# Softmax of layer 3 with its scan tile laid out head by head, and the table sums of the dense part on VectorE

### What is the reference?

```python
def _L2_gnn_ref(x, edge_index, dist_weight, W0, W1):
    ...
    side_embed = jax.ops.segment_sum(w[:, None] * x[col], row, num_segments=n)
    bi_embed = x * side_embed
    return side_embed @ W0.T + bi_embed @ W1.T

def _L3_gnn_ref(h, r_feat, edge_feat, edge_index, ...):
    ...
    kv_input = jnp.concatenate([edge_feat, r_feat, h[dst], h[src]], -1)
    k = _mlp(kv_input, hk_w1, hk_b1, hk_g, hk_beta, hk_w2, hk_b2).reshape(-1, NH, dh)
    ...
    q = _mlp(h, hq_w1, hq_b1, hq_g, hq_beta, hq_w2, hq_b2).reshape(-1, NH, dh)
    logits = (q[dst] * k).sum(-1) / np.sqrt(dh)
    seg_max = jax.ops.segment_max(logits, dst, num_segments=n)
    ex = jnp.exp(logits - seg_max[dst])
    denom = jax.ops.segment_sum(ex, dst, num_segments=n)
    ...
```

### What was edited?

In `softmax_3` the tile M is stored head by head (each head's 1,760 values side by side) and no longer with the four heads interleaved; the instructions and their number stay. The join of chunk 1 goes ahead of the scans of chunk 2. In `mix_2` the two additions of the tables move from GpSimd into VectorE's program, one at the head of its step and one behind the product of the step. TensorE's last product of the query (`ps_o`) goes from the head of its step to the end, its operand `qT` gets two buffers, and VectorE's reading of it goes from the end of its step to the head. A bias buffer shares memory with `tsum`.

```diff
 def mix_2
-        q1, qT = st.sb("q1", [P, 2, 2, D]), st.sb("qT", [P, 2, P])
+        q1, qT = st.sb("q1", [P, 2, 2, D]), st.sb("qT", [P, 2, 2, P])
...
+        bk = tsum[:, 1, 1, :]
...
-            @block.gpsimd
-            def _(pool):
-                for j in range(HT):
-                    arrived(pool, tab_in, j, GS)
-                    a = tab[:, j % 2]
-                    nc.gpsimd.tensor_tensor(a[:, 0:2], a[:, 0:2], a[:, 2:4], ALU.add).then_inc(part_ready, 1)
-                    after(pool, part_ready, j)
-                    after(pool, side_ready, j, 2)
-                    nc.gpsimd.tensor_tensor(tsum[:, j % 2], a[:, 0], a[:, 1], ALU.add).then_inc(tsum_ready, 1)
-
             @block.tensor
...
                 for s in range(1, HT + 9):
-                    j = s - 8
-                    if 0 <= j < HT:
-                        after(pe, qT_ready, j)
-                        after(pe, q_kept, j, 1)
-                        for u in range(2):
-                            t = pe.matmul(ps_o[:, u * GO:(u + 1) * GO], qT[:, u, :], wq2[:], start=True, stop=True)
-                        t.then_inc(q_done, 1)
...
                         t.then_inc(mixed, 1)
+                    j = s - 8
+                    if 0 <= j < HT:
+                        after(pe, qT_ready, j)
+                        after(pe, q_kept, j, 1)
+                        for u in range(2):
+                            t = pe.matmul(ps_o[:, u * GO:(u + 1) * GO], qT[:, j % 2, u, :], wq2[:], start=True, stop=True)
+                        t.then_inc(q_done, 1)
...
             @block.scalar
...
-                        after(act, q_done, j, 1)
-                        nc.scalar.activation(qT[:], ps_q[:, 0:2 * P].rearrange("p (u e) -> p u e", u=2), ACT.Relu,
+                        after(act, q_done, j, 2)
+                        nc.scalar.activation(qT[:, j % 2], ps_q[:, 0:2 * P].rearrange("p (u e) -> p u e", u=2), ACT.Relu,
...
             @block.vector
...
+                def add_pairs(j):
+                    arrived(dve, tab_in, j, GS)
+                    a = tab[:, j % 2]
+                    nc.vector.tensor_tensor(a[:, 0:2], a[:, 0:2], a[:, 2:4], ALU.add).then_inc(part_ready, 1)
+
+                def add_tables(j):
+                    a = tab[:, j % 2]
+                    after(dve, part_ready, j)
+                    after(dve, side_ready, j, 2)
+                    nc.vector.tensor_tensor(tsum[:, j % 2], a[:, 0], a[:, 1], ALU.add).then_inc(tsum_ready, 1)
+
+                add_pairs(0)
+                add_tables(0)
                 for s in range(1, HT + 10):
+                    if s < HT:
+                        add_pairs(s)
+                    j = s - 9
+                    if 0 <= j < HT:
+                        after(dve, q_done, j)
+                        nc.vector.scalar_tensor_tensor(
...
                         nc.vector.tensor_tensor(side[:, 1], side[:, 0], h2[:, j % 3], ALU.mult).then_inc(bi_ready, 1)
+                    if s < HT:
+                        add_tables(s)
...
 def softmax_3
-            return M[:, c % 2, :].rearrange("p (e h) -> p e h", h=HQ)
+            return M[:, c % 2, :].rearrange("p (h e) -> p e h", h=HQ)
...
                 join(0)
+                join(1)
                 scans(2)
-                join(1)
                 scans(3)
```

More of the change, by code:

```diff
@@ L1570, in mix_2 @@
         w01, wp, wq2 = st.sb("w01", [P, 2, D]), st.sb("wp", [P, 5 * D]), st.sb("wq2", [P, GO])
-        bq, bq2, bk = st.sb("bq", [P, D]), st.sb("bq2", [P, GO]), st.sb("bk", [P, D])
+        bq, bq2 = st.sb("bq", [P, D]), st.sb("bq2", [P, GO])
         cols, mean = st.sb("cols", [P, 2]), st.sb("mean", [P, 6])
@@ L1599, in mix_2 @@
               (bq[:], ins["L3_brow"][2 * D:3 * D].partition_broadcast(P)), (bq2[:, 0:D], ins["L3_brow"][3 * D:4 * D].partition_broadcast(P)),
-              (bk[:], ins["L3_kvrow"][0:D].partition_broadcast(P)), (cols[:], ins["L3_qcols"])]
+              (bk, ins["L3_kvrow"][0:D].partition_broadcast(P)), (cols[:], ins["L3_qcols"])]
         NWL = 16 * len(WL)
@@ L1757, in heads @@
                     return x.rearrange("p (h e) -> p h e", e=DH3)
-                fold.link(nc.vector.tensor_tensor(junk[:, 0, :], wq2[:, 0:D], bk[:], ALU.mult))
+                fold.link(nc.vector.tensor_tensor(junk[:, 0, :], wq2[:, 0:D], bk, ALU.mult))
                 fold.link(nc.vector.tensor_reduce(wq2[:, D:GO], heads(junk[:, 0, :]), AX, ALU.add))
-                fold.link(nc.vector.tensor_tensor(junk[:, 1, :], bq2[:, 0:D], bk[:], ALU.mult))
+                fold.link(nc.vector.tensor_tensor(junk[:, 1, :], bq2[:, 0:D], bk, ALU.mult))
                 fold.link(nc.vector.tensor_reduce(bq2[:, D:GO], heads(junk[:, 1, :]), AX, ALU.add))
@@ L1770, in _ @@
                 fold.end()
-                for s in range(1, HT + 10):
+                def add_pairs(j):
[9 more added lines that the diff above has]
+                add_tables(0)
+                for s in range(1, HT + 10):
+                    if s < HT:
[4 more added lines that the diff above has]
+                        nc.vector.scalar_tensor_tensor(
+                            out=kvq[:, j * 2 * KQ:(j + 1) * 2 * KQ].rearrange("p (w c) -> p w c", w=2)[:, :, 0:GO],
+                            in0=ps_o[:, 0:2 * GO].rearrange("p (w d) -> p w d", w=2), scalar=float(DH3) ** -0.5,
+                            in1=bq2[:].unsqueeze(1).broadcast_to([P, 2, GO]), op0=ALU.mult, op1=ALU.add).then_inc(q_kept, 1)
                     j = s - 4
@@ L1844, in _ @@
                         t.then_inc(qvar_ready, 1)
[L1845 to L1851, removed]
 G3 = 2
```

### What does the profiler show before the change?

How to read it: one execution, slowest core, us unless ns; L and a number is a source line. 1 busy time by engine, 2 the same in 40 slices (tenths; PEclk the granted TensorE clock), 3 DMA queues, 4 the chain that set the end, 5 groups by cost and what they waited for, 6 DMA issues and landing times. The chain is left out here.

```text
span 14248.6 us, 262806 instructions
## 1 busy us (share of the span) xinstructions
PE 9778.3 (69%) x50542; PEld 8212.0 (58%) x50543; DVE 9408.0 (66%) x33123; ACT 4372.9 (31%) x11434; POOL 9271.1 (65%) x8716
## 2 busy tenths in 40 slices
PE   3566665698777775444444454569999999990897
PEld 1555555545666665344444444457777777770786
DVE  4667677766555555555555555568777778788898
ACT  2111111242000000211111111246666666661673
POOL 2777777203777775688888888537777777771113
PEclk9888888897555555666666666789999999995998
DMA  5444444254333333555555555545555555551995
GB/s 185 124 127 129 128 128 128 83 202 158 106 107 107 104 107 101 83 70 70 70 70 70 69 70 70 115 134 145 146 145 145 145 145 146 145 146 54 248 239 141
DMA packets 2084145, 1747.51 MB, mean 123 GB/s; under 512 B 655256, under 2 KB 1809529, under 8 KB 2069371
## 3 DMA queue, kind: packets, MB, share of 16 engines
q0 software_dynamic: 485696, 722.14, 25.3%
q1 hardware_dynamic: 1534906, 965.68, 24.2%
q10 hardware_dynamic: 63360, 57.70, 1.4%
HBM read 1280.80 MB, written 525.27 MB: 127 GB/s over the span
## 5 line engine op out<-in xcount | busy, mean ns | idle before, releaser
L1465 POOL DMA_INDIRECT scratch_side<-e_sums,e_index x1760 | 2771.9, 1575 | 549.1 <-issue 524.9
L1182 POOL DMA_INDIRECT e_msg<-scratch_hw,e_gidx x1760 | 1676.1, 952 | 1322.5 <-ACT e_gidx L1220 786.5
L580 POOL DMA_INDIRECT e_kv<-scratch_kv,e_gidx x1760 | 1734.3, 985 | 690.2 <-issue 510.3
L1960 POOL DMA_INDIRECT e_skv<-scratch_skv,e_gidx x1760 | 1751.8, 995 | 647.7 <-issue 546.9
L1480 PE MATMUL e_ps_j<-e_same,e_collect 128*128 128x128 f32 x3520 | 896.4, 435 | 1795.2 <-DVE e_same L1531 1795.2
L1480 PEld LDWEIGHTS e_ps_j<-e_same,e_collect 128*128 128x128 f32 x3520 | 767.3, 321 | 1915.1 <-DVE e_same L1531 1673.1
L1997 PE MATMUL e_ps_h<-l_kvq,e_spread 128*128 x3520 | 1508.1, 510 | 106.7 <-issue 60.5
L1210 PE MATMUL e_ps_a<-e_msg,e_collect 128*128 128x128 f32 x3520 | 904.0, 438 | 650.3 <-issue 358.4
L614 PE MATMUL e_ps_a<-e_vals,e_collect 128*128 128x152 f32 x3520 | 666.5, 340 | 890.6 <-DVE e_vals L701 887.4
L1210 PEld LDWEIGHTS e_ps_a<-e_msg,e_collect 128*128 128x128 f32 x3520 | 785.3, 328 | 685.1 <-issue 393.6
L614 PEld LDWEIGHTS e_ps_a<-e_vals,e_collect 128*128 128x128 f32 x3520 | 552.9, 217 | 1003.4 <-issue 523.9
(11 more groups left out here) (334 smaller groups left out, 23275.0 us busy)
## 6 DMA issues: line engine op xcount, KB each, us to landing
e_srow<-scratch_srcrow SPq DMA_DIRECT2D x440, 256.0 KB, 3.4
scratch_v<-e_vo SPq DMA_DIRECT2D x440, 256.0 KB
s_vin<-scratch_v SPq DMA_DIRECT2D x440, 256.0 KB, 4.2
scratch_hw<-m_hw SPq DMA_DIRECT2D x98, 1024.0 KB, 4.2
e_attr<-scratch_attr SPq DMA_DIRECT2D x1760, 34.0 KB
scratch_attr<-in_attr SPq DMA_DIRECT2D x68, 832.0 KB
e_dlr<-scratch_dlrow SPq DMA_DIRECT2D x440, 128.0 KB, 3.2
e_dlr<-scratch_dlrow ACTq DMA_DIRECT2D x440, 128.0 KB, 3.1
```

The source lines that it names most:

```text
L580: pool.indirect_dma_start(out=kv[:, b % KB, u, :], out_offset=None, in_=dram.kv, in_offset=bass.IndirectOffsetOnAxis(ap=gidx[:, b // KB, b ...
L1182: pool.indirect_dma_start(out=msg[:, b % KB, u, :], out_offset=None, in_=dram.hw, in_offset=bass.IndirectOffsetOnAxis(ap=gidx[:, b // KB, ...
L1465: pool.indirect_dma_start(out=dram.side[u], out_offset=bass.IndirectOffsetOnAxis(ap=index[:, b % KB, u:u + 1], axis=0), in_=sums[:, b % KB ...
L1960: pool.indirect_dma_start(out=skv[:, b % B3, u, :], out_offset=None, in_=dram.skv, in_offset=bass.IndirectOffsetOnAxis(ap=gidx[:, b // B3, ...
```

### How long did it take before?

| | before |
|---|---|
| time, median of 3 | 14250.11 us (14238.89 to 14253.34) |
| the profiled execution: its time / its span | 14250.64 us / 14248.6 us |
| busy: PE, DVE, ACT, POOL | 69%, 66%, 31%, 65% |
| mean granted TensorE clock | 0.784 of full speed |
| dense part of layer 3, first to last instruction | about 9086 to 9522 us of the span |
| in 9141 to 9502 us: PE, DVE, ACT, POOL busy | 233.6, 217.1, 136.1, 79.3 us of 361 us |
| softmax, first load to last store issued | about 12850 to 13188 us |

### Faster or slower?

About level: a run takes 0.33% less time than it did.

| | before | after |
|---|---|---|
| time, median of 8 | 14251.73 us | 14199.72 us |
| ratio | | 0.9967, 95% interval 0.9956 to 0.9977 |
| the profiled execution: its time / its span | 14250.64 / 14248.6 us | 14200.15 / 14198.4 us |
| dense part: first table load issued to start of the last `kvq` write | 434.9 us | 413.3 us |
| softmax: its first load to the first load of `s_vin` | 372.2 us | 346.4 us |

The kernel became 0.33% faster, 52 us by the medians. It was forecast to be 112 us faster, and the time lies just above the range. Of the 50.2 us by which the spans differ, 21.6 lie in the dense part, 25.8 in the softmax and its store, and 2.8 elsewhere.

A forecast was written before the change was run, and what follows sets the result against it. The prediction took a loop through three engines to pace the dense part and VectorE to be the softmax's path; 65 + 16 + 43 - 4 - 8 = 112 us gave 14,138 us, range 14,085 to 14,195.

The forecast's parts named there:

- The loop: Dense part: opening the loop through TensorE, VectorE and ScalarE was to gain 65 of VectorE's 105.9 us of waiting.
- the loop that the forecast had named: Dense part: from TensorE's step end to the query read at VectorE's head, through the product and the transposes back.
- Hold and additions cancel: Dense part: 58 us less on the normalising instruction without GpSimd, 59 us more for the additions on VectorE.
- The second join first: Softmax: with the second join ahead, one of three exposures to GpSimd's subtraction was to go, 16 us less.
- The layout: Softmax: head-wise joins at 2.0 us instead of 3.34 save 43 us; slower subtractions give back 4 and 8 us.

### Why was the prediction wrong?

**What the measured gain is.** The kernel became 52 us faster (ratio 0.9967), where 112 were forecast. The dense part gave 21.6 us (65 forecast) and the softmax 25.8 (47 forecast). In the softmax the head-wise layout is the whole gain: with the interleaved tile put back, that stage took 371.8 us, with the head-wise one 346.4, and before the change 372.2. In the dense part either half of the change alone gives a gain, and both together give less than the better one: against 434.9 us before, the stage took 399.0 with the two additions on VectorE alone, 417.2 with the new place of the query product and its reading alone, and 413.3 with both. The additions' move is the main cause of the gain there (35.9 us by itself), and the new order on top of it costs 14 us.

**The loop, forecast at 65 us: this step failed.** The forecast said that TensorE's wait for the query's reading (137 us) and VectorE's wait behind it (105.9 us) would go, and that a new loop, through the query's reading, VectorE's product and the transposes, would take back 40 of the 105.9 us. The 40 us was an allowance: the loop's instructions were not added up. The waits did go, but the stage gained 21.6 us, so about 84 of the 105.9 came back. The loop that sets the step has an edge that the forecast did not see: TensorE's projection of one pair may only overwrite its tile in PSUM (the memory that TensorE writes to) when VectorE has read the pair before, and that read stood late in VectorE's step. With the query product moved behind the projection, the loop reads: query product, `kvq` write, VectorE's step as far as that read (3.5 us), projection, mixing (the product with layer 2's weights) and query product (3.8 us), and the hand-overs between them: 7.45 us. The timeline of the changed kernel shows one turn, from one `kvq` write to the next:

```profile
9285.62 0.46 DVE L1782 SCALAR_TENSOR_TENSOR l_kvq<-m_ps_o,m_bq 128x288 f32<-128x288 f32 x1 [4.49 <-PE m_ps_o L1689]
...
9288.70 0.41 DVE L1840 TENSOR_TENSOR m_q<-m_ps_p,m_bq 128x256 f32<-128x256 f32 x1
...
9289.25 1.10 PE L1673 MATMUL m_ps_kv<-m_wp,m_hT 128*128 128x512 f32 x2 [1.04 <-DVE m_q L1840]
...
9292.38 0.66 PE L1689 MATMUL m_ps_o<-m_wq,m_qT 128*128 128x144 f32 x4
...
9293.08 0.46 DVE L1782 SCALAR_TENSOR_TENSOR l_kvq<-m_ps_o,m_bq 128x288 f32<-128x288 f32 x1 [2.81 <-PE m_ps_o L1689]
```

With the additions back on GpSimd and the new order kept, the shortest steps took 7.11 us: the smaller addition, 0.42 us, stands in this loop. Before the change the same read was never waited for, because TensorE began its step only when VectorE had ended its own. Two more things lay behind it. ScalarE waited for a store that SyncE issues last in its step (36.3 us in the changed kernel), and TensorE, waiting in mid-step, got 1.2 GHz for a part of every second or third step (mean granted clock 0.93, and 0.90 before the change), which made it 9.14 us instead of 7.45. With the read moved to the head the full-speed step fell to 6.17 us, but the store and the clock ate most of it (403.9 us). With the store moved alone nothing changed (413.9 us). With both, the steps took 6.18 us at a granted clock of 1.00, and the stage 326.7 us; TensorE then waited in its step only for VectorE's product (1.0 us) and for the normalised pair (0.2 us), so this is the loop that the forecast had named. It was right that this loop exists, and wrong that it is the longest one. The 87 us between the change and that run are accounted for by 1.28 us of loop in each of some 40 steady steps (51 us), 15 slow-clock steps of 1.69 us more (25 us), and the rest in the filling and draining of the pipeline. That the slow steps went because TensorE's waits became shorter is argued from their going together; no run changed the clock alone.

**Hold and additions cancel: only the sizes were right.** The normalising instruction was indeed held by GpSimd's additions; it lost 55.0 us (84.3 to 29.3), where 58 were forecast, and the additions took 54.3 us, where 59 were. The step that failed is to set them off against each other as if both lay on the path. In the old order the hold was on the loop and the larger addition fell into VectorE's idle time: moving the additions alone gained 35.9 us of stage. In the new order they do about cancel: 417.2 us with the additions on GpSimd, 411.9 to 416.7 on VectorE.

**The second join first, forecast at 16 us: this step failed.** The forecast counted that one of three exposures (times in which VectorE stands or is held for GpSimd's subtraction) would go, and so took a scan to run freely beside the subtraction. One of the four scans under the second subtraction took 24.34 us instead of 3.82. The wait before the scans became a hold on a scan, and with the join put back behind the scans the stage took 346.8 us against 346.4. Three exposures stayed three.

**The layout, forecast at 43 less 12 us: the mechanism right, one term too small.** The join's instruction fell from 3.34 to 2.05 us, 41 us in 32 instructions. VectorE's four last subtractions rose from 7.7 to 12.9 us, 5.2 where 4 were forecast. GpSimd's subtraction rose from 15.6 to 20.2 us undisturbed, and as it is exposed three times, VectorE was held for 60.9 us (20.55 + 20.52 + 19.8), where it had stood still or been held for 46.9 (15.77 + 15.76 + 15.4): 14 us where 8 were forecast, for the forecast counted two exposures of 8 us and halved them. 41.3 less 5.2 less 14.0 is 22.1 us on VectorE; about 4 us more came from the stretch between VectorE's last subtraction and the next stage's first load (36.2 us before, 32.2 after), which no run takes apart.

The Trainium skill has the rule behind the joins in "Vector Engine (DVE) Microarchitecture Reference", section 5.2: a port streams at the full rate only over runs of at least two adjacent words, with 1.054 ns a column for contiguous operands and 1.71 to 1.98 where one or all of them hop 4 KiB at every element. The trace agrees in direction and roughly in size: the join's 3343 ns over 1760 elements is 1.90 ns, its 2052 ns side by side is 1.17, and the last subtraction, whose one source now hops 7,040 bytes, went from 1.13 to about 1.9. The Trainium skill states in "GPSIMD Engine Reference", section 7, about half as much again for GpSimd's reads of SBUF with a step above 8 bytes; the trace shows the direction with 29% to 34% (15.58 to 20.17 and 20.90 us).

### What carries over to other kernels?

Before an operation is moved to the other end of a software-pipelined step, write down for every single-buffered tile which engine's read frees it and where in its step that read stands: a wait that costs nothing today can be the next loop, and two or three such waits can hide one behind the other, so that each alone shows little when removed (here 9 and 0 us, and 87 together). Price work that moves to another engine by where it lands in that engine's waits, not by its duration. And where GpSimd works beside VectorE on SBUF, look in the trace for single instructions whose maximum is far above their median: a wait that turned into a hold has been moved, not removed.

### What did the runs show of the hardware?

- A float32 scan on VectorE is held by a GpSimd elementwise instruction as the joins are: one scan took 24,340 ns against a median of 3824 while GpSimd subtracted (a join 22,593 against 2052), and in the run with the interleaved tile 19,021 against 3826. The normalising instruction averaged 900 ns beside GpSimd's additions and 342 without them. The Trainium skill says in "Advanced Engine Details and Errata", section VectorE Performance Modes, that VectorE's second SBUF port is shared with GpSimd, and that GpSimd's instructions and VectorE's two-port ones block each other. The trace agrees in that the hold covers the whole of the subtraction: a join was held for 20.5 us beside one of 20.9, and in the kernel before for 15.4 beside one of 15.6.
- The hold goes both ways: the subtraction that began 0.04 us after a scan took 24.47 us, against 20.17 and 20.90 for the other two, about one scan of 3.82 us more. With the tile interleaved, the one that began beside a scan took 19.16 us against 15.58.
- TensorE's granted clock changed from step to step inside one stage: 0.93 on average where TensorE was busy for 165.6 of 240 us, with matmul pairs of 1.10 and 2.04 us in neighbouring steps, and 1.00 where it was busy for 194.1 of 240 us. The busy time alone does not order the runs: with the old place of the query product the clock was 0.94 at 159.4 us, with the projection read first 0.87 at 173.8 us.
